# A switch feed-forward that scatters expert outputs to token order instead of gathering them

## The chip, the cores and the metric

The kernel runs on one core of one Trainium2 chip. The metric is the device time of one execution in microseconds (us). TensorE (PE) multiplies matrices, VectorE (DVE), ScalarE (ACT) and GpSimd (POOL) do elementwise work, SyncE (SP) only issues transfers. Indirect transfers, whose rows go to or come from computed row numbers, are issued by POOL; plain ones here by SP and ACT.

## The reference

The input x has 32 sequences of 128 tokens of 128 features (float32). Four layers follow, each a cross-attention and a feed-forward, each added to x with a gate `tanh(g)`. The change touches only the feed-forward of the last layer, a mixture with one expert per token:

```
xt = layernorm(x).reshape(1, 4096, 128)
probs = softmax(xt @ router_w)               # 8 experts
gate, idx = max(probs), argmax(probs)        # one expert per token
pos = place of the token among those of its expert, in token order
dispatch = one_hot(idx) * one_hot(pos, 512)  # a token past place 512 is dropped
h = relu(expert_inputs @ w1[e] + b1[e])      # 128 -> 512
y = h @ w2[e] + b2[e]                        # 512 -> 128
x = x + tanh(g_ffn[3]) * gate * y            # dropped tokens get nothing
```

## The kernel before

The residual x lies in SBUF as `x_res`, 128 partitions (the place s in a sequence) by 32 sequences b of 128 features. Token number b*128+s is thus column block b of partition s. Each sublayer is a block of five programs, one per engine, ordered by semaphores. A block ends when all engines have drained; then its semaphores are cleared and a barrier of all engines follows (`sublayer`, L55).

`switch_ffn` (the block of L2398) runs through these stages:

- **Norm and routing scores.** Eight groups of four sequences: DVE computes statistics and the normalised `xn`, POOL the inverse root (L146), PE transposes and multiplies by the router. At the same time SP fills the table `rows_in` in DRAM (4096 slots, eight experts by 512, and 4096 rows of overflow) with zeros (L2437), from a tile that POOL has set.
- **Routing.** DVE alone, with two matmuls between, works out a slot `dest` for each token, and `gidx` for the way back (L2592 to L2654).
- **Dispatch.** POOL issues 32 indirect scatters, one per sequence, each of 128 rows of 512 bytes from `xn` to `rows_in` (L2556). A scatter waits for the one four before it.
- **Experts.** SP waits for all scatters and loads eight times 512 rows (`rows`, L2441). PE transposes them, multiplies by w1 (L2470) and by w3, which holds the reference's w2 (L2478); ACT applies relu; DVE adds b2 into `rows` (L2658, semaphore `y`); SP stores each expert's result to `rows_out` (L2446).
- **Way back.** When all eight stores have landed, POOL issues 32 indirect gathers, one per sequence, from `rows_out` into `xn` (L2564), in four lanes again. DVE multiplies each by the token's weight and adds it to x (L2665).

After the block of `switch_ffn` and its barrier a last block stores the whole of x with one transfer of 2048 KB (L2884, waited for at L2881).

Of the kernel before, what the change touches and what calls it, by code (L numbers as in the profile page):

```python
# [2373 lines left out]
@sublayer  # L2374
def switch_ffn(nc, ctx, m, weights):

# [10 lines left out]
    GROUP = 4  # L2387
    NORM = 4
    s = semaphores(nc, ctx, "f3", "zero init stats mv var_eps rstd sub0 xn xt_ps xt r_ps r mx sub exp den gate eq key kmax idx "
                   "oh cnt_ps pre excl pos sel place base over tok alt1 alt dest gidx wt wtg iota tri one in0 in1 in2 in3 in4 "  # L2390
                   "in5 in6 in7 xet_ps xet up_ps h y_ps y out sc0 sc1 sc2 sc3 g0 g1 g2 g3 x")
    expert_in = [s.in0, s.in1, s.in2, s.in3, s.in4, s.in5, s.in6, s.in7]
    scattered = [s.sc0, s.sc1, s.sc2, s.sc3]
    gathered = [s.g0, s.g1, s.g2, s.g3]
    rows_in = nc.dram_tensor("f3_rows_in", (E * CAP + B * S, D), F32, kind="Internal").ap()
    rows_out = nc.dram_tensor("f3_rows_out", (E * CAP, D), F32, kind="Internal").ap()

    with ExitStack() as mem:  # L2398
        def sb(name, shape, dt=F32):
            return mem.enter_context(nc.sbuf_tensor("f3_" + name, shape, dt))  # L2400

        wr, w1, w3, b1, b2 = weights.wr, weights.w1, weights.w3, weights.b1, weights.b2
        zeros = sb("zeros", [128, 8 * D])
        tri = sb("tri", [S, S])
# [4 lines left out]
        var_eps, rstd = sb("var", [S, B]), sb("rstd", [S, B])  # L2409
        xn = sb("xn", [S, B, D])  # L2410
        xt = [sb(f"xt{k}", [D, GROUP, S]) for k in range(2)]
        r, sub, eq, key, oh = (sb(n, [S, B, E]) for n in ("r", "sub", "eq", "key", "oh"))
        cum = [sb(f"cum{k}", [S, B, E]) for k in range(2)]
        pos, sel = sb("pos", [S, B, E]), sb("sel", [S, B, E])
        mx, den, gate, kmax, idx, place, base, over, alt1, alt, dest_f, gidx_f, keep, wt, wtg = (
            sb(n, [S, B]) for n in ("mx", "den", "gate", "kmax", "idx", "place", "base", "over", "alt1", "alt", "destf",
                                    "gidxf", "keep", "wt", "wtg"))
        dest, gidx = sb("dest", [S, B], U32), sb("gidx", [S, B], U32)
        rows = sb("rows", [128, E, TILES * D])
        xet = [sb(f"xet{k}", [D, CAP]) for k in range(2)]  # L2420
# [9 lines left out]
        @block.sync  # L2430
        def _(sp):
            if 6 not in PHASES:
                weights.load(sp)
            sp.wait_ge(s.zero, 1)
            empty = rows_in[0:E * CAP, :].rearrange("(p r) d -> p (r d)", p=128)
            for i in range(4):
                sp.dma_start(empty[:, 8 * D * i:8 * D * (i + 1)], zeros[:]).then_inc(s.init, 16)  # L2437
            for l in range(4):
                sp.wait_ge(scattered[l], 16 * (B // 4))
            for e in range(E):  # L2440
                sp.dma_start(rows[:, e, :].rearrange("p (k d) -> p k d", d=D),  # L2441
                             rows_in[CAP * e:CAP * (e + 1), :].rearrange("(k p) d -> p k d", p=128)
                             ).then_inc(expert_in[e], 16)
            for e in range(E):
                sp.wait_ge(s.y, e + 1)
                sp.dma_start(rows_out[CAP * e:CAP * (e + 1), :].rearrange("(k p) d -> p k d", p=128),  # L2446
                             rows[:, e, :].rearrange("p (k d) -> p k d", d=D)).then_inc(s.out, 16)
            sp.wait_ge(s.out, 16 * E)

# [7 lines left out]
        def inputs(pe, e):  # L2457
            pe.wait_ge(expert_in[e], 16)
            if e >= 2:
                pe.wait_ge(s.xet, e - 1)  # L2460
            for k in range(TILES):
                mm = pe.transpose(tp[:, e % 2, 128 * k:128 * k + 128], rows[:, e, D * k:D * k + D], m.ident[:])  # L2462
            mm.then_inc(s.xet_ps, 1)
# [73 lines left out]
        @block.gpsimd  # L2537
        def _(pool):
            pool.memset(zeros[:], 0.0).then_inc(s.zero, 1)
            pool.iota(experts[:], [[1, E]], base=0, channel_multiplier=0, allow_small_or_imprecise_dtypes=True  # L2540
                      ).then_inc(s.iota, 1)
            pool.iota(token[:], [[S, B]], base=0, channel_multiplier=1, allow_small_or_imprecise_dtypes=True
                      ).then_inc(s.iota, 1)
            pool.memset(ones[:], 1.0).then_inc(s.one, 1)
            pool.wait_ge(s.one, 1)
            pool.affine_select(tri[:], ones[:], [[1, S]], ALU.is_ge, 0.0, 0, -1).then_inc(s.tri, 1)
            for i in range(B // NORM):
                part = slice(NORM * i, NORM * i + NORM)
                pool.wait_ge(s.var_eps, i + 1)
                inverse_root(pool, rstd[:, part], var_eps[:, part], m, s.rstd)  # L2550
            pool.wait_ge(s.init, 64)
            pool.wait_ge(s.dest, 1)
            for b in range(B):
                if b >= 4:
                    pool.wait_ge(scattered[b % 4], 16 * (b // 4))
                pool.indirect_dma_start(rows_in, bass.IndirectOffsetOnAxis(ap=dest[:, b:b + 1], axis=0), xn[:, b, :], None  # L2556
                                        ).then_inc(scattered[b % 4], 16)
            pool.wait_ge(s.out, 16 * E)
            for l in range(4):
                pool.wait_ge(scattered[l], 16 * (B // 4))  # L2560
            for b in range(B):
                if b >= 4:
                    pool.wait_ge(gathered[b % 4], 16 * (b // 4))
                pool.indirect_dma_start(xn[:, b, :], None, rows_out, bass.IndirectOffsetOnAxis(ap=gidx[:, b:b + 1], axis=0)  # L2564
                                        ).then_inc(gathered[b % 4], 16)

        @block.vector
        def _(dve):
# [48 lines left out]
            while step < B:  # L2617
# [21 lines left out]
                                     ).then_inc(s.alt1, 1)  # L2639
            dve.tensor_scalar(gidx_f[:], base[:], -1.0, float(E * CAP - 1), ALU.add, ALU.min).then_inc(s.gidx, 1)  # L2640
            dve.wait_ge(s.alt1, 1)
# [4 lines left out]
            dve.wait_ge(s.alt, 2)  # L2646
            dve.wait_ge(s.gidx, 1)
            dve.tensor_copy(gidx[:], gidx_f[:])
            dve.tensor_copy(dest[:], dest_f[:]).then_inc(s.dest, 1)
# [3 lines left out]
            dve.wait_ge(s.wt, 1)  # L2653
            dve.tensor_scalar(wtg[:], wt[:], m.tg[:, 7:8], None, ALU.mult).then_inc(s.wtg, 1)  # L2654
            dve.wait_ge(weights.rest, 64)
            for e in range(E):
                dve.wait_ge(s.y_ps, e + 1)
                dve.tensor_tensor(rows[:, e, :].rearrange("p (k d) -> p k d", d=D),  # L2658
                                  yps[:, e % 2, :].rearrange("p (k d) -> p k d", d=D),
                                  b2[:, D * e:D * e + D].unsqueeze(1).broadcast_to([128, TILES, D]), ALU.add  # L2660
                                  ).then_inc(s.y, 1)
            dve.wait_ge(s.wtg, 1)
            for b in range(B):
                dve.wait_ge(gathered[b % 4], 16 * (b // 4 + 1))
                dve.scalar_tensor_tensor(xb[:, b, :], xn[:, b, :], wtg[:, b:b + 1], xb[:, b, :], ALU.mult, ALU.add  # L2665
                                         ).then_inc(s.x, 1)
# [31 lines left out]

def run_phases(nc, ctx, m, io):

# [32 lines left out]
    with ExitStack() as mem:  # L2733
        if 7 in PHASES:
            f3 = weights_of(nc, mem, "f3w", (
                ("wr", [D, E], io["L3_ffn_router_w"]),
                ("w1", [D, E, 4, 128], io["L3_ffn_w1"].rearrange("d e (c p) -> d e c p", p=128)),
                ("w3", [128, E, 4, D], io["L3_ffn_w2"].rearrange("e (c p) n -> p e c n", p=128)),
                ("b1", [128, E, 4], io["L3_ffn_b1"]),
                ("b2", [128, E * D], io["L3_ffn_b2"].rearrange("e d -> (e d)").partition_broadcast(128))))  # L2740
            m.load_next = f3.load
        if 6 in PHASES:
            l3_attention(nc, m, Names(bq=io["L3_xattn_bq"], bk=io["L3_xattn_bk"]))
        if 7 in PHASES:
            switch_ffn(nc, m, f3)

def bass_flamingo_gated_stack(nc, io, out):
    with ExitStack() as ctx:
# [128 lines left out]

        run_phases(nc, ctx, m, io)

        with nc.Block() as block:  # L2881
            @block.sync
            def _(sp):
                sp.dma_start(out.rearrange("b s d -> s b d"), m.x[:].rearrange("p (b d) -> p b d", d=D)  # L2884
                             ).then_inc(m.s_out, 16)
                sp.wait_ge(m.s_out, 16)

# [21 lines left out]
```

## Time and profile before

| what | value |
|---|---|
| three runs, median (lowest to highest) | 2800.3 us (2795.37 to 2803.54) |
| the profiled execution's own time | 2799.59 us |
| its span, first to last instruction | 2797.8 us |
| mean granted TensorE clock | 0.923 of full speed |
| PE / DVE / ACT / POOL busy over the span | 85% / 58% / 43% / 22% |
| software DMA queue (POOL's): packets, MB | 2048, 4.20 |

Shares are means over the whole kernel, more than nine tenths of which the change doesn't touch. The stage that it touches begins at 2593.2 us of the span. All times of instructions below count from the span's start; the profiled execution's own time is 1.8 us longer than its span.

### The profile page before, as it was taken

The page shows a single profiled execution, that of the slowest core. Times are in us where ns is not written, and L with a number is a line of the kernel's source. Part 1 is how long each engine was busy: PE and PEld are TensorE (multiplying, and loading weights), DVE is VectorE, ACT ScalarE, POOL GpSimd, SP SyncE. Part 2 cuts the span into 40 slices and gives each one's busy share as a digit, 9 for nine tenths or more (in the row PEclk, how much of TensorE's full clock was granted, in tenths as well). Part 3 has the DMA queues.
Part 4 walks back from the last instruction along what each step waited for, and adds up shares of the span by engine and source line. Part 5 has one row for each costly group of instructions (what it writes and reads, how often), then busy time and mean ns, then how long its engine had stood idle before and what let it go on. Part 6 is the DMA issues. An engine that isn't in the chain of part 4 may idle for free. (4 is left out here: it accounts for less than half of the span.)

```text
span 2797.8 us, 52034 instructions
## 1 busy us (share of the span) xinstructions
PE 2391.1 (85%) x20366; PEld 1687.8 (60%) x20366; DVE 1622.5 (58%) x4391; ACT 1212.4 (43%) x2434; POOL 609.2 (22%) x756
## 2 busy tenths in 40 slices
PE   4999999589999999998999998999998456888371
PEld 2777777467787777776566664666666223565351
DVE  4999999655555655547556653444543773544401
ACT  3676677355443555436333321333333572344030
POOL 2444434200000000004000004222221234120414
PEclk9999999799999999999899998999999557999586
DMA  2000000200000000010000000000000002000122
GB/s 84 4 3 3 2 3 1 100 9 1 0 0 0 0 0 0 0 36 10 1 0 0 0 1 12 2 2 2 2 2 2 1 0 69 2 2 2 48 62 71
DMA packets 34127, 37.54 MB, mean 13 GB/s; under 512 B 5024, under 2 KB 27968, under 8 KB 33344
## 3 DMA queue, kind: packets, MB, share of 16 engines
q1 hardware_dynamic: 26256, 22.59, 2.5%
q10 hardware_dynamic: 5680, 8.75, 1.0%
q0 software_dynamic: 2048, 4.20, 0.5%
q8 instruction: 101, 1.65, 0.3%
q14 instruction: 42, 0.34, 0.0%
HBM read 27.14 MB, written 8.39 MB: 13 GB/s over the span
## 5 line engine op out<-in xcount | busy, mean ns | idle before, releaser
L146 POOL TENSOR_TENSOR f_rstd<-f_var,minus_half 128x1 f32<-128x1 f32 (+1 forms) x136 | 80.0, 606 | 946.2 <-DVE f_var L128 759.3
L1662 DVE TENSOR_REDUCE a_low<-a_s 128x4 f32<-128x820 f32 x128 | 129.4, 1011 | 224.0 <-PE a_s L1382 224.0
L829 DVE SCALAR_TENSOR_TENSOR f_hh<-f_ps,f_bu,f_hg 128x256 f32<-128x256 f32 x256 | 112.1, 480 | 151.5 <-ACT f_hg L691 151.5
L691 ACT ACTIVATE f_hg<-f_ps,f_bg 128x256 f32<-128x256 f32 x256 | 107.5, 471 | 210.2 <-PE f_ps L614 210.1
L1129 ACT ACTIVATE f_silu<-f_up 128x512 f32<-128x512 f32 x128 | 76.5, 597 | 228.1 <-PE f_up L1077 227.9
L1205 DVE TENSOR_TENSOR f_hid<-f_silu,f_up 128x512 f32<-128x512 f32 x128 | 88.0, 688 | 108.8 <-ACT f_silu L1129 106.8
L614 PE MATMUL f_ps<-f_sl_all,f_wg 128*128 128x256 f32 x512 | 137.2, 390 | 5.7 <-DVE f_hh L829 5.7
L1086 PEld LDWEIGHTS f_y<-f1w_w,f_hid 128*128 128x128 f32 x1024 | 123.1, 192 | 26.8 <-issue 26.8
L1076 PE MATMUL f_up<-f_xt,f1w_w 128*128 128x512 f32 x256 | 133.9, 605 | 2.9 <-DVE f_hid L1205 2.8
L1077 PE MATMUL f_up<-f_xt,f1w_w 128*128 128x512 f32 x256 | 131.6, 596 | 0.0
L614 PE MATMUL f_ps<-f_sl_all,f_wu 128*128 128x256 f32 x512 | 131.4, 379 | 0.0
L1382 PE MATMUL a_s<-a_km,a_qt 32*128 32x154 f32 (+1 forms) x1024 | 128.5, 368 | 0.0
L1621 POOL TENSOR_SCALAR_AFFINE_SELECT a_ptx<-a_ptx 128x1024 f32<-128x1024 f32 x64 | 68.4, 1093 | 265.9 <-ACT a_ptx L1515 265.9
L628 PE MATMUL f_ps<-f_wd,f_hh 128*64 128x128 f32 x2048 | 125.9, 276 | 0.0
L1086 PE MATMUL f_y<-f1w_w,f_hid 128*128 128x128 f32 x1024 | 123.4, 275 | 0.0
L628 PEld LDWEIGHTS f_ps<-f_wd,f_hh 128*64 128x64 f32 x2048 | 110.5, 137 | 19.5 <-issue 18.6
L2116 DVE TENSOR_REDUCE a_low<-a_s 128x8 f32<-128x616 f32 x64 | 51.1, 798 | 102.4 <-PE a_s L1842 102.4
L614 PEld LDWEIGHTS f_ps<-f_sl_all,f_wg 128*128 128x128 f32 x512 | 92.0, 189 | 27.0 <-DVE f_hh L829 17.1
L1515 ACT ACTIVATE a_ptc<-a_t 77x1024 f32<-77x1024 f32 x64 | 61.8, 1015 | 107.4 <-PE a_t L1405 107.3
L614 PEld LDWEIGHTS f_ps<-f_sl_all,f_wu 128*128 128x128 f32 x512 | 97.3, 190 | 13.2
L146 POOL TENSOR_TENSOR a_rstd<-a_var,minus_half 128x1 f32<-128x1 f32 x64 | 35.3, 552 | 315.5 <-DVE a_var L114 315.4
L664 ACT ACTIVATE f_t_all<-f_ps,f_tneg 128x128 f32<-128x128 f32 x256 | 89.6, 455 | 26.4 <-DVE f_tneg L786 26.4
(449 smaller groups left out, 5907.2 us busy)
## 6 DMA issues: line engine op xcount, KB each, us to landing
f1w_w<-in_L_ffn_W ACTq DMA_DIRECT2D x3, 1024.0 KB, 7.2
f_wg<-in_L_ffn_Wg SPq DMA_DIRECT2D x1, 2048.0 KB, 8.9
f_wu<-in_L_ffn_Wu SPq DMA_DIRECT2D x1, 2048.0 KB, 13.3
f3w_w<-in_L_ffn_w ACTq DMA_DIRECT2D x1, 2048.0 KB, 8.2
f_rows_in<-f_zeros SPq DMA_DIRECT2D x4, 512.0 KB, 4.4
f_rows<-f_rows_in SPq DMA_DIRECT2D x8, 256.0 KB, 5.2
f_rows_out<-f_rows SPq DMA_DIRECT2D x8, 256.0 KB, 2.3
out_x<-x_res SPq DMA_DIRECT2D x1, 2048.0 KB, 8.7
```

The source lines that it names most:

```text
L146: pool.tensor_tensor(out, in_, m.minus_half[0:in_.shape[0], 0:n], ALU.pow).then_inc(done, 1)
L614: mm = pe.matmul(out[:, c, :], w[:, e, 128 * c:128 * c + 128], rhs, start=True, stop=True)
L628: mm = pe.matmul(eo_ps[k][64 * half:64 * half + 64, l, :], hh[e % 4][:, c, SE * l:SE * l + SE], wd[:, e, c, :], start=(c == 0), stop=(c == 1))
L664: ex = act.activation(lane[l].t[:, c, :], ps[l][:, c // 4, c % 4 * S:c % 4 * S + S], ACT.Exp, bias=lane[l].tneg[:, c:c + 1], accum_out=lan ...
L691: ge = act.activation(hg[e % 2][:, c, :], gate_ps[e % 2][:, c, :], ACT.Gelu, bias=bg[:, e, c:c + 1])
L829: mul = dve.scalar_tensor_tensor(hh[e % 4][:, c, :], up_ps[k][:, c, :], bu[:, e, c:c + 1], hg[k][:, c, :], ALU.add, ALU.mult)
L1076: pe.matmul(up[:, 2 * k, :], w1[:, e, c, :], xt[parity][:], start=True, stop=True)
L1077: pe.matmul(up[:, 2 * k + 1, :], w2[:, e, c, :], xt[parity][:], start=True, stop=True).then_inc(s.up_ps, 1)
L1086: mm = pe.matmul(yps[:, e % 2, D * l:D * l + D], hid[(e * FC + c) % NH][:, S * l:S * l + S], w3[:, e, c, :], start=(c == 0), stop=(c == FC ...
L1205: dve.tensor_tensor(hid[(e * FC + c) % NH][:], silu[c][:], up[:, 2 * c + 1, :], ALU.mult).then_inc(s.h, 1)
L1382: mm = pe.matmul(out[k][:, :, part], qt[n % 2][row, st, l, :], km[n % 2][row, l, st, :, part], start=False, stop=last)
L1662: dve.tensor_reduce(low_g, s_ps[:, :, 0:2 * SK].rearrange("p g (j n) -> p g j n", j=PAIR), AX.X, ALU.max, negate=True).then_inc(s.mx, 1)
```

## The change

A row of `rows_in` grows from 128 to 129 numbers: the last is its token's number. It is written once into the new tile `row`, beside `xn`. Empty slots carry numbers from 4096 up, so that each has a row of its own. The fill tile `empty` is set in four parts between the inverse roots; four fills go to `rows_in`, and four more zero the token part of `rows_out`, which now has 8192 rows. After the loads of the experts' rows DVE converts the number column to `slot_token`. When an expert's bias is added POOL scatters its 512 rows to token order with four indirect transfers. SP waits for all 32 of these, loads the result back into `xn` with eight plain transfers of four sequences, and stores each four sequences of x as soon as DVE has added them. `gidx`, the eight stores of expert outputs, the 32 gathers and the last block go away.

```diff
-    rows_in = nc.dram_tensor("f3_rows_in", (E * CAP + B * S, D), F32, kind="Internal").ap()
-    rows_out = nc.dram_tensor("f3_rows_out", (E * CAP, D), F32, kind="Internal").ap()
+    rows_in = nc.dram_tensor("f3_rows_in", (E * CAP + B * S, D + 1), F32, kind="Internal").ap()
+    rows_out = nc.dram_tensor("f3_rows_out", (B * S + E * CAP, D), F32, kind="Internal").ap()
...
+        row = sb("row", [S, B, D + 1])
+        xn = row[:, :, 0:D]
...
-            sp.wait_ge(s.zero, 1)
-            empty = rows_in[0:E * CAP, :].rearrange("(p r) d -> p (r d)", p=128)
+            slots = rows_in[0:E * CAP, :].rearrange("(p r) d -> p r d", p=128)
+            tokens = rows_out[0:B * S, :].rearrange("(p r) d -> p r d", p=128)
             for i in range(4):
-                sp.dma_start(empty[:, 8 * D * i:8 * D * (i + 1)], zeros[:]).then_inc(s.init, 16)
+                sp.wait_ge(s.zero, i + 2)
+                sp.dma_start(slots[:, 8 * i:8 * (i + 1), :], empty[:, 8 * i:8 * (i + 1), :]).then_inc(s.init, 16)
+            for i in range(4):
+                sp.dma_start(tokens[:, 8 * i:8 * (i + 1), :], empty[:, 8 * i:8 * (i + 1), 0:D]).then_inc(s.init, 16)
             for l in range(4):
                 sp.wait_ge(scattered[l], 16 * (B // 4))
             for e in range(E):
-                sp.dma_start(rows[:, e, :].rearrange("p (k d) -> p k d", d=D),
-                             rows_in[CAP * e:CAP * (e + 1), :].rearrange("(k p) d -> p k d", p=128)
+                sp.dma_start(rows[:, e, :, :], rows_in[CAP * e:CAP * (e + 1), :].rearrange("(k p) d -> p k d", p=128)
                              ).then_inc(expert_in[e], 16)
-            for e in range(E):
-                sp.wait_ge(s.y, e + 1)
-                sp.dma_start(rows_out[CAP * e:CAP * (e + 1), :].rearrange("(k p) d -> p k d", p=128),
-                             rows[:, e, :].rearrange("p (k d) -> p k d", d=D)).then_inc(s.out, 16)
-            sp.wait_ge(s.out, 16 * E)
+            for l in range(4):
+                sp.wait_ge(placed[l], 16 * (E * TILES // 4))
+            own = rows_out[0:B * S, :].rearrange("(b s) d -> s b d", s=S)
+            for g in range(B // GROUP):
+                part = slice(GROUP * g, GROUP * (g + 1))
+                sp.dma_start(xn[:, part, :], own[:, part, :]).then_inc(back[g], 16)
+            result = out.rearrange("b s d -> s b d")
+            for g in range(B // GROUP):
+                part = slice(GROUP * g, GROUP * (g + 1))
+                sp.wait_ge(s.x, GROUP * (g + 1))
+                sp.dma_start(result[:, part, :], m.x[:].rearrange("p (b d) -> p b d", d=D)[:, part, :]).then_inc(m.s_out, 16)
+            sp.wait_ge(m.s_out, 16 * (B // GROUP))
...
-            pool.memset(zeros[:], 0.0).then_inc(s.zero, 1)
+            pool.iota(empty[:, :, D], [[1, B]], base=B * S, channel_multiplier=B, allow_small_or_imprecise_dtypes=True
+                      ).then_inc(s.zero, 1)
...
+            pool.iota(row[:, :, D], [[S, B]], base=0, channel_multiplier=1, allow_small_or_imprecise_dtypes=True
+                      ).then_inc(s.iota, 1)
...
                 inverse_root(pool, rstd[:, part], var_eps[:, part], m, s.rstd)
-            pool.wait_ge(s.init, 64)
+                if i < 4:
+                    pool.memset(empty[:, 8 * i:8 * (i + 1), 0:D], 0.0).then_inc(s.zero, 1)
+            pool.wait_ge(s.init, 128)
+            pool.wait_ge(s.iota, 3)
             pool.wait_ge(s.dest, 1)
...
-                pool.indirect_dma_start(rows_in, bass.IndirectOffsetOnAxis(ap=dest[:, b:b + 1], axis=0), xn[:, b, :], None
+                pool.indirect_dma_start(rows_in, bass.IndirectOffsetOnAxis(ap=dest[:, b:b + 1], axis=0), row[:, b, :], None
                                         ).then_inc(scattered[b % 4], 16)
-            pool.wait_ge(s.out, 16 * E)
-            for l in range(4):
-                pool.wait_ge(scattered[l], 16 * (B // 4))
-            for b in range(B):
-                if b >= 4:
-                    pool.wait_ge(gathered[b % 4], 16 * (b // 4))
-                pool.indirect_dma_start(xn[:, b, :], None, rows_out, bass.IndirectOffsetOnAxis(ap=gidx[:, b:b + 1], axis=0)
-                                        ).then_inc(gathered[b % 4], 16)
+            pool.wait_ge(s.slot_token, E)
+            for e in range(E):
+                pool.wait_ge(s.y, e + 1)
+                for k in range(TILES):
+                    if e:
+                        pool.wait_ge(placed[k], 16 * e)
+                    pool.indirect_dma_start(rows_out, bass.IndirectOffsetOnAxis(ap=slot_token[:, e, k:k + 1], axis=0),
+                                            rows[:, e, k, 0:D], None).then_inc(placed[k], 16)
...
-            dve.tensor_scalar(gidx_f[:], base[:], -1.0, float(E * CAP - 1), ALU.add, ALU.min).then_inc(s.gidx, 1)
...
-            dve.wait_ge(s.gidx, 1)
-            dve.tensor_copy(gidx[:], gidx_f[:])
...
+            for e in range(E):
+                dve.wait_ge(expert_in[e], 16)
+                dve.tensor_copy(slot_token[:, e, :], rows[:, e, :, D]).then_inc(s.slot_token, 1)
...
-                dve.wait_ge(gathered[b % 4], 16 * (b // 4 + 1))
+                dve.wait_ge(back[b // GROUP], 16)
...
-        with nc.Block() as block:
-            @block.sync
-            def _(sp):
-                sp.dma_start(out.rearrange("b s d -> s b d"), m.x[:].rearrange("p (b d) -> p b d", d=D)
-                             ).then_inc(m.s_out, 16)
-                sp.wait_ge(m.s_out, 16)
```

## Rows read from the trace of the kernel before

**Rows 1.** Windows of four stretches: length, busy us by engine, clock, DMA share, GB/s

```profile
2631.50:2674.00 42.50, 0.00 (x0) 0.00 (x0) 0.24 (x1) 0.00 (x0) 30.92 (x32) 0.50 0.15 50
...
2677.00:2739.50 62.50, 62.43 (x352) 45.40 (x352) 4.88 (x8) 26.57 (x40) 0.00 (x0) 0.96 0.20 55
...
2742.70:2784.20 41.50, 0.00 (x0) 0.00 (x0) 11.01 (x32) 0.00 (x0) 30.23 (x32) 0.51 0.20 51
2784.20:2797.80 13.60, 0.00 (x0) 0.00 (x0) 0.23 (x1) 0.00 (x0) 0.00 (x0) 0.50 0.54 154
```

**Rows 2.** Chain of work that ended last, last sublayer: start us, us, what

```profile
2631.42 0.84 issue
...
2671.67 2.22 DMA f_rows_in<-f_xn,f_dest
...
2673.97 2.84 DMA f_rows<-f_rows_in
...
2739.47 0.70 DVE f_rows L2658
2740.19 2.27 DMA f_rows_out<-f_rows
2742.47 0.26 issue
...
2781.47 2.59 DMA f_xn<-f_rows_out,f_gidx
2784.08 0.35 DVE x_res L2665
```

**Rows 3.** Tile f_xn: count, ns min/median/max, first and last start us, forms

```profile
L2556 POOL DMA_INDIRECT f_rows_in<-f_xn,f_dest x32: 954/958/1237, 2632.3 to 2671.7; - x32
L2564 POOL DMA_INDIRECT f_xn<-f_rows_out,f_gidx x32: 940/944/981, 2742.7 to 2781.5; - x32
L2665 DVE SCALAR_TENSOR_TENSOR x_res<-f_xn,f_wtg,x_res x32: 350/352/353, 2745.7 to 2784.1; 128x128 f32<-128x128 f32 x32
```

**Rows 4.** Tile f_rows: loads, bias adds, and its transfers' time to landing

```profile
L2441 SPq DMA_DIRECT2D f_rows<-f_rows_in x8: 370/507/1372, 2674.0 to 2678.0; - x8
L2658 DVE TENSOR_TENSOR f_rows<-f_y,f3w_b x8: 691/692/694, 2691.7 to 2739.5; 128x512 f32<-128x512 f32 x8
...
DMA to landing us min/median/max: 2.3/2.6/6.1
```

**Rows 5.** Timeline, DVE, the bias add of the seventh expert

```profile
2735.90 0.69 DVE L2658 TENSOR_TENSOR f_rows<-f_y,f3w_b 128x512 f32<-128x512 f32 x1 [6.32 <-PE f_y L2478]
```

**Rows 6.** Lines of the block ends and of the last store

```profile
L2398 POOLq DRAIN x1: 8718/8718/8718, 2779.0 to 2779.0; - x1
...
L2398 SPq EVENT_SEMAPHORE x1: 17/17/17, 2787.9 to 2787.9; - x1
...
L55 SPq EVENT_SEMAPHORE  x2: 17/17/17, 2593.1 to 2788.7; - x2
...
L2884 SPq DMA_DIRECT2D out_x<-x_res x1: 378/378/378, 2788.8 to 2788.8; - x1
...
L2881 SPq COMPARE_BRANCH x1: 38/38/38, 2797.5 to 2797.5; - x1
```

**Rows 7.** DMA issues: engine, count, KB each, median us to landing

```profile
f_rows_in<-f_zeros SPq DMA_DIRECT2D x4, 512.0 KB, 4.4
...
out_x<-x_res SPq DMA_DIRECT2D x1, 2048.0 KB, 8.7
```

**Rows 8.** Timeline: POOL and DVE instructions near those that the change touches

```profile
2593.17 0.95 POOL L2539 MEMSET f_zeros<- 128x1024 f32 x1 [80.50 <-POOLq L55]
...
2602.06 1.38 POOL L146 TENSOR_TENSOR f_rstd<-f_var,minus_half 128x4 f32<-128x4 f32 x1 [1.22 <-DVE f_var L2585]
...
2630.53 0.18 DVE L2640 TENSOR_SCALAR f_gidxf<-f_base 128x32 f32<-128x32 f32 x1
...
2631.10 0.18 DVE L2648 CAST f_gidx<-f_gidxf 128x32 uint32<-128x32 f32 x1
```

More of the change, by code:

```diff
@@ L2374, in switch_ffn @@
 @sublayer
-def switch_ffn(nc, ctx, m, weights):
+def switch_ffn(nc, ctx, m, weights, out):
     E, F = 8, 512
@@ L2389, in switch_ffn @@
     s = semaphores(nc, ctx, "f3", "zero init stats mv var_eps rstd sub0 xn xt_ps xt r_ps r mx sub exp den gate eq key kmax idx "
-                   "oh cnt_ps pre excl pos sel place base over tok alt1 alt dest gidx wt wtg iota tri one in0 in1 in2 in3 in4 "
-                   "in5 in6 in7 xet_ps xet up_ps h y_ps y out sc0 sc1 sc2 sc3 g0 g1 g2 g3 x")
+                   "oh cnt_ps pre excl pos sel place base over tok alt1 alt dest wt wtg iota tri one in0 in1 in2 in3 in4 "
+                   "in5 in6 in7 xet_ps xet up_ps h y_ps y slot_token sc0 sc1 sc2 sc3 pl0 pl1 pl2 pl3 bk0 bk1 bk2 bk3 bk4 bk5 bk6 bk7 x")
     expert_in = [s.in0, s.in1, s.in2, s.in3, s.in4, s.in5, s.in6, s.in7]
     scattered = [s.sc0, s.sc1, s.sc2, s.sc3]
-    gathered = [s.g0, s.g1, s.g2, s.g3]
-    rows_in = nc.dram_tensor("f3_rows_in", (E * CAP + B * S, D), F32, kind="Internal").ap()
-    rows_out = nc.dram_tensor("f3_rows_out", (E * CAP, D), F32, kind="Internal").ap()
+    placed = [s.pl0, s.pl1, s.pl2, s.pl3]
+    back = [s.bk0, s.bk1, s.bk2, s.bk3, s.bk4, s.bk5, s.bk6, s.bk7]
+    rows_in = nc.dram_tensor("f3_rows_in", (E * CAP + B * S, D + 1), F32, kind="Internal").ap()
+    rows_out = nc.dram_tensor("f3_rows_out", (B * S + E * CAP, D), F32, kind="Internal").ap()
     with ExitStack() as mem:
@@ L2402, in switch_ffn @@
         wr, w1, w3, b1, b2 = weights.wr, weights.w1, weights.w3, weights.b1, weights.b2
-        zeros = sb("zeros", [128, 8 * D])
+        empty = sb("empty", [128, B, D + 1])
         tri = sb("tri", [S, S])
@@ L2409, in switch_ffn @@
         var_eps, rstd = sb("var", [S, B]), sb("rstd", [S, B])
-        xn = sb("xn", [S, B, D])
+        row = sb("row", [S, B, D + 1])
+        xn = row[:, :, 0:D]
         xt = [sb(f"xt{k}", [D, GROUP, S]) for k in range(2)]
@@ L2414, in switch_ffn @@
         pos, sel = sb("pos", [S, B, E]), sb("sel", [S, B, E])
-        mx, den, gate, kmax, idx, place, base, over, alt1, alt, dest_f, gidx_f, keep, wt, wtg = (
+        mx, den, gate, kmax, idx, place, base, over, alt1, alt, dest_f, keep, wt, wtg = (
             sb(n, [S, B]) for n in ("mx", "den", "gate", "kmax", "idx", "place", "base", "over", "alt1", "alt", "destf",
-                                    "gidxf", "keep", "wt", "wtg"))
-        dest, gidx = sb("dest", [S, B], U32), sb("gidx", [S, B], U32)
-        rows = sb("rows", [128, E, TILES * D])
+                                    "keep", "wt", "wtg"))
+        dest, slot_token = sb("dest", [S, B], U32), sb("slot_token", [128, E, TILES], U32)
+        rows = sb("rows", [128, E, TILES, D + 1])
         xet = [sb(f"xet{k}", [D, CAP]) for k in range(2)]
@@ L2461, in inputs @@
             for k in range(TILES):
-                mm = pe.transpose(tp[:, e % 2, 128 * k:128 * k + 128], rows[:, e, D * k:D * k + D], m.ident[:])
+                mm = pe.transpose(tp[:, e % 2, 128 * k:128 * k + 128], rows[:, e, k, 0:D], m.ident[:])
             mm.then_inc(s.xet_ps, 1)
@@ L2657, in _ @@
                 dve.wait_ge(s.y_ps, e + 1)
-                dve.tensor_tensor(rows[:, e, :].rearrange("p (k d) -> p k d", d=D),
+                dve.tensor_tensor(rows[:, e, :, 0:D],
                                   yps[:, e % 2, :].rearrange("p (k d) -> p k d", d=D),
@@ L2696, in weights_of, with run_phases @@
     return Names(load=load, first=first, rest=rest, **tiles)
-def run_phases(nc, ctx, m, io):
+def run_phases(nc, ctx, m, io, out):
     ios = Names(ctx=io["ctx_1024"])
@@ L2744, in run_phases @@
         if 7 in PHASES:
-            switch_ffn(nc, m, f3)
+            switch_ffn(nc, m, f3, out)
 def bass_flamingo_gated_stack(nc, io, out):
@@ L2877, in _ @@
                 dve.tensor_scalar(m.maskneg[:], m.mask[:], NEG, None, ALU.mult).then_inc(setup.vec, 1)
-        run_phases(nc, ctx, m, io)
-        with nc.Block() as block:
-            @block.sync
-            def _(sp):
-                sp.dma_start(out.rearrange("b s d -> s b d"), m.x[:].rearrange("p (b d) -> p b d", d=D)
-                             ).then_inc(m.s_out, 16)
-                sp.wait_ge(m.s_out, 16)
+        run_phases(nc, ctx, m, io, out)
 def kernel(**inputs):
```

## The prediction

> **What bounds the kernel now.** I read the windows of the last sublayer first, to see which engine works in each stretch [rows 1]. Two stretches stand out: in both POOL alone is busy, about 31 of 42.5 us and 30 of 41.5 us, and its work is the 32 scatters and the 32 gathers. Between them lies the stretch of the experts, 62.5 us in which PE is busy without a gap and POOL does nothing. The reader should see that idle POOL: it is the room into which the change puts work.
>
> Then the chain of waits that ended last [rows 2] tells whether those stretches are on the path, and they are: destinations ready, 0.84 us until POOL starts, scatters, 2.22 us landing, 2.84 us for the first expert's load, experts, last bias add, 2.27 us of store, gathers, the last DVE add, which ends at 2784.43. The tile's own rows [rows 3] give the pace: 958 ns busy per scatter and 39.4 us between the first and the last start, 1.27 us each (31 steps); 38.8 us and 1.25 us for the gathers. The adds follow at 0.35 us each, so the gathers set that pace, not DVE.
>
> Last, the block ends [rows 6]. DVE is done at 2784.43, but POOL's drain began at 2779.0 and took 8.72 us, so the block ended at 2787.7, 5.3 us after POOL's last gather was issued (2781.47 + 0.94). Then 0.8 us for the semaphores and the barrier, the store of x from 2788.8 with 8.7 us to landing [rows 7], and 0.3 us to the end.
>
> **The change, part by part.** I count from y(7), the end of the last bias add (2740.17 [rows 2]), and treat first what lies ahead of it.
>
> *Fills and POOL's start.* The one memset of 0.95 us (1024 elements) becomes four, each behind an inverse root [rows 8]. Per group POOL then needs 1.38 + 0.95 = 2.33 us, and DVE feeds it every 2.6 us; a root is used one group later, so even a memset of 1.3 us in its strided form is covered. The fourth ends near 2604.5. Behind it on SP stand one fill and four zeroings of 512 KB; priced at 4.4 us and, for pieces of 512 bytes, at the whole 8.7 us of the 2 MB store [rows 7], they land by 2618. Queued behind POOL's wait for them is the first scatter, due at 2632: 14 us of cover. Cost 0; without the cover it would be what they are late. Two more small iotas of POOL sit under the first statistics, also 0.
>
> *Routing.* The two gidx instructions go [rows 8], each 0.18 us with its neighbours overlapping by half: 0.2 us gained.
>
> *Dispatch with rows of 516 bytes.* No row shows an indirect transfer with such a row. Below, it costs nothing: still 128 rows, and scatter and gather cost POOL the same (958 and 944 ns), so its time seems to go with the number of rows. Above, each row becomes two pieces (512 + 4 bytes) and POOL's 958 ns doubles: 32 x 0.96 = 30.7 us. The two rows that I have are at the lower end, and I take 0. A landing somewhat slower costs only once, and the wait four back leaves 5 us for 2.2.
>
> *Expert loads.* The first load took 2.84 us, and the eight landed within 10.1 us (the last issued at 2678.0 and 6.1 us to landing [rows 4]). With rows of 516 bytes the first may be unchanged, or carry twice the pieces, which by the spacing of the eight landings ((10.1 - 2.84) / 7 = 1.04 us) is some 1 us more. I take 0.2. The later loads are covered: expert 7's rows are wanted about 50 us later. 
>
> *slot_token.* Eight DVE copies of 4 numbers, some 0.2 us each, wait for the loads, the last landing at 2684.1. Queued behind them is the first bias add at 2691.7 [rows 4]: 7 us of cover, cost 0. POOL waits for them with nothing queued that could start earlier.
>
> *Scatters during the experts.* Bias adds come every 7.37 us (from 2691.7 [rows 4] to the seventh at 2735.9 [rows 5], six steps), except the last, 3.57 us after the seventh. Four scatters take 4 x 1.27 = 5.1 us, so POOL keeps up through expert 5. Expert 6's begin 0.26 to 0.89 us after its add ends at 2736.6 (the wake-ups after the stores and after dest [rows 2, 3]); I take 0.5. Thus the first of the last eight starts at -3.1 us counted from y(7), the eighth 7 x 1.27 later at +5.8, and it lands at +8.0 with 2.22 us. The old store of expert outputs, 2.27 us, and all 32 gathers are gone from the path.
>
> *Plain loads back.* Eight transfers of 256 KB with pieces of 512 bytes, the very shape of the experts' loads before: issued from +8.0, first landing 2.84 us later, last 10.1 us later, at +18.1. DVE adds as they land: four adds at about 0.28 us (0.35 less the overlap) against 1.04 us between landings, so the last add ends near +19.3.
>
> *Stores in eight parts.* SP issues all loads first (5.4 us from first to last), then the stores, each of them behind its four adds. Loads and stores use the same transfer engines: the 2 MB store kept them busy for 0.54 x 13.6 = 7.3 us [rows 1]. Lower bound: they overlap fully with the loads, and only the last part, 2.27 us like an expert's store, follows the adds: +21.6. Upper bound: nothing overlaps, +19.3 + 8.7 = +28.0. I take the case in which the stores queue right behind the loads without a pause. Then the part of the 8.7 us in which the engines were not busy, 8.7 - 7.3 = 1.4 us, is paid once and not again: +18.1 + 7.3 = +25.4. This is nearest to the rows, because the loads, 2.1 MB in 10.1 us with their own start in it, leave the engines little idle time to fill.
>
> *End.* 0.35 us from landing to block end, and 0.8 us for semaphores and barrier, which now stand behind the store instead of ahead of it: +26.6. POOL's drain, 5.3 us behind its last scatter, would end at +12, covered by the loads.
>
> **Sum.** Before, y(7) to the end of the span is 2797.8 - 2740.17 = 57.6 us; after, 26.6: 31.0 us gained. With 0.2 gained in routing and 0.2 lost in the first load it stays 31.0. The profiled execution's own time, 2799.6, becomes 2768.6; it lies 0.7 us under the median of the runs, so against that median I would say 2769.3, and forecast 2768.6. Its own range, from the bounds of the stores (-3.8 and +2.6), of the wake-up and the first load (about 1 us) and of the runs' spread of 4 us: 2761 to 2776.
>
> **Rivals.**
>
> *POOL pays for the odd row (slower or level).* If POOL's cost went with pieces, dispatch would take up to 30.7 us more, leaving 2799. It decides at 31.0 / 32 = 0.97 us more per scatter, a pitch of 2.24 us: above that the kernel is slower than before, at a pitch of 2.6 us by 12 us (2811). Against it: equal prices of scatter and gather. For it: no row with a length that isn't a power of two. Half-way, 0.4 us each, would give 2781. Chances: half-way 0.05, level 0.03, slower 0.04.
>
> *Each transfer pays its fixed time in turn.* If the sixteen parts ran one after another, eight loads at 2.84 and eight stores at 2.27 us are 40.9 us instead of 17.4 from +8.0: 2792, within 0.3% of before. Against it: the eight expert loads landed 1.04 us apart though each alone needs 2.84. The Trainium skill (DMA: Bandwidth & Descriptors, Rules for kernel authors) asks for 1 MiB or more per transfer, which speaks against cutting the output into eight; the landings here don't agree with a cost in series. Chance 0.03.
>
> *The scatters don't hide.* If POOL's pitch beside busy PE, ACT and DVE rose over 1.84 us (7.37 / 4), it would fall behind; at 2.2 us the 32 end at 2692.5 + 70.4 + 2.2 = 2765, 17 us later than I have it: 2786. Against it: the gathers kept 1.25 us beside DVE's adds. Chance 0.03.
>
> *Loads and stores overlap fully.* The lower bound above, 2764.8; inside the forecast's own range.
>
> **Numbers.** The forecast has 0.82, with the overlap inside it. Runs of this kernel spread over 0.3%, 8.4 us, about what can be told from no change. Faster: 0.82 + 0.05 + 0.03 = 0.90; within: 0.03 + 0.03 = 0.06; slower 0.04. The range 2761 to 2780 leaves out the rivals above it and some of the forecast's own edge, about 0.18.
>
> **What the new profile would show.** Dispatch scatters still 0.96 us at a pitch of 1.27; PE's first expert transpose at 2677 within 0.5; scatters of rows_out in groups of four between bias adds, the last one starting 5 to 6 us after the last add; eight loads landing about 1 us apart; DMA busy throughout the last 16 us; the POOL drain over before the last load. Wrong would be: a scatter pitch over 1.5 us in either place, stores that begin only after the last add, or a gap between the zeroing and the first scatter.

## The result, and the profile after

Four runs of the changed kernel have a median of 2768.68 us (2761.57 to 2771.19), four of the kernel before 2797.84 us (2792.44 to 2803.54): a ratio of 0.9879, 95% interval 0.9862 to 0.9896. The forecast was 2768.6.

The runs of one kernel spread by 6 to 13 us, and once by 16. The work ahead of the change is part of it: the last sublayer started at 2593.2 us of the span in the profile before and at 2595.2 after, and in the profiles of the experiments anywhere from 2586.7 to 2602.5. So below I mostly compare the **stage**, from DVE's first statistics of the last feed-forward to the end of the span. Before it is 2797.8 - 2593.2 = 204.6 us, after it is 2766.7 - 2595.2 = 171.5 us: 33.1 us less. The profiled executions' own times, 2799.59 and 2768.39, differ by 31.2, since the stage began 2.0 us later.

Windows of the changed kernel (length; busy us and count of PE, PEld, DVE, ACT, POOL; granted clock as a share of 2.4 GHz; DMA share, which adds up the time of all packets and so can exceed 1; GB/s): dispatch, experts, last scatters, and the way back with the stores.

```profile
2633.30:2675.90 42.60, 0.00 (x0) 0.00 (x0) 0.27 (x2) 0.00 (x0) 30.92 (x32) 0.50 0.15 50
2678.90:2741.30 62.40, 61.67 (x352) 45.21 (x352) 6.79 (x16) 26.57 (x40) 25.63 (x27) 0.97 0.18 54
2741.30:2749.20 7.90, 0.00 (x0) 0.00 (x0) 0.02 (x1) 0.00 (x0) 4.99 (x6) 0.67 0.15 50
2749.20:2766.70 17.50, 0.00 (x0) 0.00 (x0) 8.65 (x32) 0.00 (x0) 0.00 (x0) 0.50 0.85 240
```

Against [rows 1]: dispatch is what it was. In the experts POOL, idle before, is now busy for 25.6 us, and PE is none the slower. The 41.5 us of gathers and the 13.6 us behind them have become 7.9 and 17.5.

The end of its chain of waits (start us, us, what), to be laid beside [rows 2]:

```profile
2675.93 2.86 DMA f_rows<-f_rows_in
...
2737.06 0.70 DVE f_rows L2675
...
2738.03 2.21 DMA f_rows_out<-f_rows,f_slot_token
...
2746.86 2.26 DMA f_rows_out<-f_rows,f_slot_token
...
2750.70 5.35 DMA f_row<-f_rows_out
...
2756.07 5.34 DVE x_res L2682 x20
```

The chain no longer passes through the eighth expert: it runs from the seventh expert's bias add through POOL's last eight scatters, then the loads and the adds.

The groups of the transfers (count; ns min/median/max; first and last start), for [rows 3] and [rows 4]:

```profile
L2573 POOL DMA_INDIRECT f_rows_in<-f_row,f_dest x32: 954/958/1237, 2634.2 to 2673.6; - x32
...
L2581 POOL DMA_INDIRECT f_rows_out<-f_rows,f_slot_token x32: 952/958/961, 2694.4 to 2746.9; - x32
...
L2675 DVE TENSOR_TENSOR f_rows<-f_y,f3w_b x8: 691/692/692, 2692.9 to 2740.6; 128x512 f32<-128x512 f32 x8
...
L2453 SPq DMA_DIRECT2D f_row<-f_rows_out x8: 360/508/2102, 2749.2 to 2753.1; - x8
...
L2458 SPq DMA_DIRECT2D out_x<-x_res x8: 394/725/1087, 2755.3 to 2761.4; - x8
```

A dispatch scatter with rows of 516 bytes takes POOL 958 ns, as with 512, and the last scatter of expert outputs starts 2746.86 - 2741.32 = 5.5 us after the last bias add. The block end, for [rows 6]:

```profile
L2399 POOLq DRAIN x1: 9032/9032/9032, 2744.1 to 2744.1; - x1
...
L2399 SPq DRAIN x1: 7/7/7, 2765.6 to 2765.6; - x1
```

POOL's drain ends at 2753.1, 5.3 us behind its last scatter (2746.86 + 0.96), and SP, which waits for the stores, now comes last.

### The profile page after: what moved, and what is told of

It reads as the page before. It is cut to its first block and busy times, and to the rows that moved or that the text cites. A ratio compares the mean times of both kernels' runs of the same rounds, so it can differ in the third digit from the quotient of the medians.

```text
span 2766.7 us, 51976 instructions
## 1 busy us (share of the span) xinstructions
PE 2385.1 (86%) x20291; PEld 1689.7 (61%) x20366; DVE 1620.8 (59%) x4397; ACT 1212.7 (44%) x2434; POOL 612.3 (22%) x761
## 3 DMA queue, kind: packets, MB, share of 16 engines
q0 software_dynamic: 2048, 4.21, 0.5%
```

## The experiments

In all of them the stage and the tail (end of the last bias add to end of the span) are read from the profile of that kernel. Before: tail 57.6 us; changed: 25.4.

**One store.** The eight partial stores become one behind the last add.

```diff
-            for g in range(B // GROUP):
-                part = slice(GROUP * g, GROUP * (g + 1))
-                sp.wait_ge(s.x, GROUP * (g + 1))
-                sp.dma_start(result[:, part, :], m.x[:].rearrange("p (b d) -> p b d", d=D)[:, part, :]).then_inc(m.s_out, 16)
-            sp.wait_ge(m.s_out, 16 * (B // GROUP))
+            sp.wait_ge(s.x, B)
+            sp.dma_start(result, m.x[:].rearrange("p (b d) -> p b d", d=D)).then_inc(m.s_out, 16)
+            sp.wait_ge(m.s_out, 16)
```

> Undoes one part of the change: x is stored with one transfer of 2048 KB after the last add, inside the same block. My theory: the eight partial stores ran while the adds went on, and that is worth what they hide. In the changed kernel the last bias add is followed by the last DVE add 20.1 us later and by the end of the span 25.4 us later. Here the store starts after the last add and takes 8.7 us to landing, then 1.3 us of block end: end of the span 30.1 us after the last bias add, so about 4.7 us slower than the changed kernel, some 2773 us. Rival: sixteen transfers of 256 KB pay a fixed time each, and one large store makes up for its late start: no slower than the changed kernel, end of the span at most 26 us after the last bias add.

Measured: tail 2769.9 - 2740.5 = 29.4 us, 4.0 longer than with parts; stage 176.5; median 2771.69 us, ratio to before 0.9904 (0.9888 to 0.9921). The parts pay, and the rival falls.

**Late scatter.** The hiding alone is undone.

```diff
+            pool.wait_ge(s.y, E)
             for e in range(E):
-                pool.wait_ge(s.y, e + 1)
                 for k in range(TILES):
```

> Undoes the hiding alone: POOL waits for all eight bias adds before the first of its 32 expert scatters; all else is as in the changed kernel. My theory: the hiding is the gain. 31 starts at 1.26 us and a landing of 2.2 us put the last landing 41.6 us after the last bias add and not 7.8, so about 34 us slower than the changed kernel, near 2802 us, slower than or level with the kernel before, although the gathers are gone. Rival: the gain comes from what replaced the gathers' adds and the last block, and the scatters beside the experts cost the experts something: then this kernel loses clearly less than 34 us, and the stretch from the first expert transpose to the last bias add (62.4 us in the changed kernel) becomes shorter by 1 us or more.

Measured: 2801.65 us, ratio to before 1.0002 (0.9991 to 1.0013); tail 2803.4 - 2744.6 = 58.8, 33.4 longer than in the changed kernel. From the first expert transpose (2682.2) to the last bias add it is 62.4 us with POOL idle, and 62.4 with POOL at work: the scatters cost the experts nothing. The experts' window of this run, to be laid beside the second one above:

```profile
2682.20:2744.60 62.40, 61.65 (x352) 45.19 (x352) 6.78 (x16) 26.56 (x40) 0.00 (x0) 0.97 0.10 27
```

Scattering instead of gathering is worth nothing by itself: this tail is 1.2 us longer than the one before, although it has the stores in parts. The place of the scatters under the experts is worth 33.4 us.

**Gathers with stores in parts.** The kernel before, with one part of the change: no last block, but the eight stores as in the change, each behind its four adds.

```diff
             sp.wait_ge(s.out, 16 * E)
+            result = out.rearrange("b s d -> s b d")
+            for g in range(B // GROUP):
+                part = slice(GROUP * g, GROUP * (g + 1))
+                sp.wait_ge(s.x, GROUP * (g + 1))
+                sp.dma_start(result[:, part, :], m.x[:].rearrange("p (b d) -> p b d", d=D)[:, part, :]).then_inc(m.s_out, 16)
+            sp.wait_ge(m.s_out, 16 * (B // GROUP))
...
```

> One part of the change alone: the kernel before, with its gathers, but x stored in eight parts inside the block of the last feed-forward, each after its four adds, and no last block. My theory: seven parts land under the gathers and the last 2.3 us after the last add; the block end is then set by POOL's drain, 5.3 us behind its last gather, and 0.9 us of semaphores and barrier follow. End of the span 4.4 us after the last add, where it is 13.4 us in the kernel before: 9 us faster than before, about 2789 us. Rival: the stores of 256 KB get into the way of the gathers, whose pitch rises from 1.25 us to 1.4 or more, and half or more of the 9 us is lost again.

Measured: tail 2797.5 - 2748.9 = 48.6 us, 9.0 shorter than before; median 2796.84, ratio 0.9973 (0.9962 to 0.9985). The gathers' pitch stayed at 1.25 us. Its gathers and its drain:

```profile
L2570 POOL DMA_INDIRECT f_xn<-f_rows_out,f_gidx x32: 941/945/987, 2751.4 to 2790.2; - x32
```

```profile
L2398 POOLq DRAIN x1: 8738/8738/8738, 2787.7 to 2787.7; - x1
```

The drain ends at 2796.4, 5.3 us behind the last gather, and the span 1.1 us after it: the drain, not the store, set this end. So 9.0 of the 32.2 us by which the change shortens the tail (57.6 to 25.4) need no scatter at all. With its stores in parts too, late scatter is 10.2 us longer than this kernel: the loads back stand behind its scatters.

**Stores from ACT.** The same eight stores stand in ACT's program, behind its last relu, and not in SP's.

```diff
-                sp.wait_ge(s.x, GROUP * (g + 1))
-                sp.dma_start(result[:, part, :], m.x[:].rearrange("p (b d) -> p b d", d=D)[:, part, :]).then_inc(m.s_out, 16)
...
+                act.wait_ge(s.x, GROUP * (g + 1))
+                act.dma_start(result[:, part, :], m.x[:].rearrange("p (b d) -> p b d", d=D)[:, part, :]).then_inc(m.s_out, 16)
```

> The changed kernel with the eight partial stores issued by ACT, so that they don't stand behind the eight loads in SP's queue. My theory: at the end the transfer engines themselves are the limit (busy nearly all of the 15 us in which 4.2 MB are loaded and stored), so the order of issue hardly matters: within 1.5 us of the changed kernel, 25.4 us from the last bias add to the end of the span becoming 24 to 26. Rival: SP's queue is the limit, since it issues loads for 6 us before the first store: stores then start 3 us earlier and the end comes 2 to 3 us earlier.

Measured: tail 25.0 us, 0.4 shorter; stage 171.4; median 2770.66, ratio 0.9887 (0.9872 to 0.9902). The first store was issued 12.0 us behind the last bias add and not 14.0, and little came of it: SP's order of issue isn't the limit.

**Half rows.** What a scatter's price goes with. The tokens of partitions 64 to 127 never reach the experts, so only the scatters are read here.

```diff
-                pool.indirect_dma_start(rows_in, bass.IndirectOffsetOnAxis(ap=dest[:, b:b + 1], axis=0), row[:, b, :], None
+                pool.indirect_dma_start(rows_in, bass.IndirectOffsetOnAxis(ap=dest[0:64, b:b + 1], axis=0), row[0:64, b, :], None
```

> The changed kernel, but each dispatch scatter moves only the first 64 of its 128 rows; the tokens of the other 64 partitions are left out of the experts, so this measures only the price of a scatter. Theory of the prediction: POOL's time goes with the number of rows, so a scatter takes 0.48 us busy and a pitch of 0.78 us, and the first expert's load comes 15 us earlier. Rival: a scatter has a price of its own whatever it moves, busy stays near 0.96 us and the pitch at 1.26 us. A part of both would lie between.

Measured, its dispatch scatters:

```profile
L2573 POOL DMA_INDIRECT f_rows_in<-f_row,f_dest x32: 895/895/1163, 2633.1 to 2670.6; - x32
```

895 ns for 64 rows against 958 for 128: 1 ns for each row left out. If that went on to no row at all, some 0.83 us would be left (an estimate; fewer than 64 rows weren't run). The first expert's load came 2.1 us earlier, where the theory has 15. Most of the price is the instruction's, and the theory of the prediction falls.

**Add into the output.** A row also carries the weight, x is stored to the output early, and the scatters add to it.

```diff
-                    pool.indirect_dma_start(rows_out, bass.IndirectOffsetOnAxis(ap=slot_token[:, e, k:k + 1], axis=0),
-                                            rows[:, e, k, 0:D], None).then_inc(placed[k], 16)
+                    pool.indirect_dma_start(flat_out, bass.IndirectOffsetOnAxis(ap=slot_token[:, e, k:k + 1], axis=0),
+                                            rows[:, e, k, 0:D], None, bounds_check=B * S - 1, oob_is_err=False,
+                                            compute_op=ALU.add).then_inc(placed[k], 16)
...
+                dve.tensor_tensor(rows[:, e, :, 0:D], rows[:, e, :, 0:D],
+                                  rows[:, e, :, D + 1].unsqueeze(2).broadcast_to([128, TILES, D]), ALU.mult).then_inc(s.y, 1)
```

> A version that goes on from the change: a row carries its token's weight too (130 numbers), x is stored to the output during the norm stage in place of the zeroing, DVE multiplies an expert's rows by their weights after the bias, and POOL's scatters add into the output itself and skip empty slots. The eight loads back, the 32 adds and the eight stores at the end go away. My theory: an adding scatter costs POOL what a plain one does and lands in about 2.2 us; the last one lands 8.4 us after the last bias add, and 1.3 us of block end follow: end of the span 9.7 us after the last bias add and not 25.4, about 15 us faster than the changed kernel, near 2754 us. Rival: adding makes POOL or the transfer dearer (a read and a write per row); above a pitch of 1.84 us the scatters fall behind the experts, and at 2.2 us the end comes about 22 us after the last bias add: 3 us faster at most.

Measured: stage 166.5 us, 5.0 shorter than the changed kernel; median 2764.44, ratio to before 0.9863 (0.9848 to 0.9878). POOL's group in it (busy us, mean ns; idle before, releasers):

```profile
L2570 POOL DMA_INDIRECT out_x<-f_rows,f_slot_token x32 | 50.1, 1565 | 30.5 <-DVE f_rows L2667 21.0 <-issue 8.2 <-DMA out_x<-f_rows,f_slot_token 1.2
```

1.57 us a scatter: the rival held, in part. At a pitch of 1.86 us POOL fell just behind, as the prediction's third rival has it for 1.84, and the last one landed 15.0 us behind the last bias add and not 8.4. The end of the span came 19.9 us behind it and not 9.7: with the loads and stores gone nothing covered POOL's drain, which ended at 2765.8, 3.7 us after that landing.

**Check only.** Which of the two new things was dear.

```diff
-                                            rows[:, e, k, 0:D], None).then_inc(placed[k], 16)
+                                            rows[:, e, k, 0:D], None, bounds_check=B * S - 1, oob_is_err=False
+                                            ).then_inc(placed[k], 16)
```

> In the version that adds into the output a scatter took POOL 1.55 us and not 0.96, so that its 32 scatters fell behind the experts. Two things were new in it: the adding, and the skipping of empty slots by a bound on the row number. Here the changed kernel's plain scatters of expert outputs get the bound alone (rows of empty slots are not written, which nobody reads). If the adding made it dear: 0.96 us as before, and the end as in the changed kernel, 25.4 us after the last bias add. If the bound did: 1.55 us, a pitch of 1.86 us, which just fails to keep up with an expert's 7.4 us, and the end about 10 us later, 35 us after the last bias add.

Measured:

```profile
L2581 POOL DMA_INDIRECT f_rows_out<-f_rows,f_slot_token x32: 982/983/994, 2696.6 to 2749.7; - x32
```

983 ns with the bound, 958 without; stage 171.3. The adding costs the other 0.58 us; the output as the target isn't what costs it, as x in the row, below, scatters there with the same bound for 983 ns.

**Routing in halves.** The changed kernel with the routing of L2609 to L2663 as a function of 16 sequences, called twice; the core of it:

```diff
+            count(0)
             router(pe, B // GROUP - 1)
...
+            count(1)
...
+                if b == B // 2:
+                    pool.wait_ge(s.dest, 2)
...
+            def route(h):
+                nonlocal pre
+                hb, n = slice(H * h, H * (h + 1)), h + 1
+                dve.wait_ge(s.r_ps, B // GROUP // 2 * n)
...
+            route(0)
+            route(1)
```

> The changed kernel with the routing made in two halves of 16 sequences: DVE routes the first half as soon as its own norm work is done, while PE still makes the last scores, and POOL begins to scatter it; the second half is routed under these scatters. My theory: what bounds the stretch is POOL's 32 scatters at 1.26 us, and they begin some 8 us earlier: first scatter 31 us after the block's first statistics and not 39, load of the first expert 8 us earlier, about 8 us faster, near 2761 us. Rival: the second half's routing comes late, or the extra DVE and PE work (some 25 instructions) pushes the first scatter back, and less than 3 us is left.

Measured: first scatter 31.4 us after the first statistics (38.9 in the changed kernel), load of the first expert 73.2 us (80.7), stage 165.1 us against 171.5; median 2764.29, ratio to before 0.9872 (0.9855 to 0.9888). The theory held for the loads, which came 7.5 us earlier. In the chain the first eight w1 matmuls then took 5.62 us against 4.49, so that 6.4 us were left of it. By the runs' medians alone the gain couldn't have been told.

**Both**, routing in halves and add into the output together:

> The two versions together: halves of the routing, and adding scatters into the output. The stretches are apart, so the gains should add up: 15 + 8 = 23 us faster than the changed kernel, near 2746 us. Rival: some of one gain is given back in the other's stretch; then the sum is short by 3 us or more.

Measured: stage 159.2 us, 12.3 shorter than the changed kernel, where the parts gave 5.0 and 6.4; they add up, to less than the 23 that were forecast, since the adding was dear and POOL's drain again ended last (at 2755.9 of 2757.0). Median 2757.86, ratio to before 0.9841 (0.9825 to 0.9856).

**x in the row.** With the halves, and with finished rows that are scattered, not added:

```diff
+                    dve.scalar_tensor_tensor(rows[:, e, k, 0:D], yps[:, e % 2, D * k:D * k + D], rows[:, e, k, 2 * D + 1:2 * D + 2],
+                                             rows[:, e, k, D:2 * D], ALU.mult, ALU.add).then_inc(s.y, 1)
...
+                    pool.indirect_dma_start(flat_out, bass.IndirectOffsetOnAxis(ap=slot_token[:, e, k:k + 1], axis=0),
+                                            rows[:, e, k, 0:D], None, bounds_check=B * S - 1, oob_is_err=False).then_inc(placed[k], 16)
```

> The version with the routing in halves, but a row carries the token's x and weight too (258 numbers, 1032 bytes), and DVE makes the finished row x + weight * (y + b2), so that a plain scatter with a bound on the row number writes it to the output: no adding, no loads back, no stores. Four DVE instructions per expert let POOL start after the first. If the adding was what made the scatters dear: pitch 1.26 us, the last one lands about 8 us after PE's last matmul, end of the span near 9.5 us after it where the changed kernel needs 26; with the 8 us from the halves some 24 us faster than the changed kernel, near 2745 us. If the bound was: a pitch of 1.86 us, and the end about 19 us after PE's last matmul, as in the version with both, near 2757 us. Dispatch with rows twice as long: still 0.96 us a scatter, if the price is the instruction's; 1.0 us or more, if bytes count.

Measured: median 2750.74, ratio to before 0.9821 (0.9803 to 0.9840), the fastest of all; stage 154.7, 16.8 shorter than the changed kernel. Its transfers and its drain:

```profile
L2576 POOL DMA_INDIRECT f_rows_in<-f_row,f_dest x32: 956/960/1244, 2625.6 to 2665.1; - x32
```

```profile
L2585 POOL DMA_INDIRECT out_x<-f_rows,f_slot_token x32: 980/983/994, 2688.4 to 2741.5; - x32
```

```profile
L2398 POOLq DRAIN x1: 8572/8572/8572, 2739.2 to 2739.2; - x1
```

Rows of 1032 bytes cost POOL 960 ns. The last scatter landed 9 us after PE's last matmul (2734.8), but the end came 14.1 and not 9.5 us after it. POOL's drain took until 2747.8, 5.3 us behind the last scatter, and 4 us of the gain went to it. My expectation had left it out, though the prediction had named it: with the loads and stores gone its cover was gone too. Most of the rest that is missing from the 24 us forecast is the first expert's load, whose rows are twice as long here (4.78 us against 2.86), and the first w1 matmuls (5.53 us against 4.49).

## Why the prediction was right

Counted from the last bias add, as the prediction did, forecast and measured:

| step | forecast | measured |
|---|---|---|
| dest ready, against before | 0.2 us earlier | 37.99 against 38.16 us after the first statistics |
| dispatch scatter, 516-byte rows | 958 ns | 958 ns |
| first expert load | 2.84 + 0.2 us | 2.86 us |
| eighth of the last scatters starts, lands | +5.8, +8.0 | +5.5, +7.8 |
| last DVE add ends | +19.3 | +20.1 |
| POOL's drain ends | +12 | +11.8 |
| last store landed | +25.4 | about +24.0 |
| end of the span | +26.6 | +25.4 |

**The mechanism** held where the experiments reached it: the gain hangs on the scatters' place under the experts (late scatter gives it all back), storing in eight parts is worth 4.0 us of it (one store), and SP's queue doesn't limit the end (stores from ACT). The terms put at nothing had their cover: the last zeroing landed at 2616.4, 17.8 us ahead of the first scatter, and the last slot_token copy ended 6.6 us ahead of the first bias add. One sign missed as it was written: PE's first expert transpose started at 2678.9 and not within 0.5 us of 2677, since the stage began 2.0 us later; counted from the first statistics it is 83.7 us in both kernels.

**One reason was wrong, though its result was right.** The step "its time seems to go with the number of rows" put the odd row at 0. Half rows shows that with half the rows a scatter still costs 0.895 us, and x in the row that it costs 0.96 us with rows of twice the bytes. The odd row is free because POOL's price hardly depends on how many rows or bytes are moved; that also does away with the rival of the dear row.

**Two terms were mis-sized, in opposite directions.** The last add came 0.8 us later, though the last load landed at +18.2, as forecast: after twelve adds DVE waited once more, and the twenty others then ran back to back at 0.267 us from 2756.07, 1.07 us for four, when the loads were no longer the limit. The prediction's own figures say as much: four adds at 0.28 us take 1.12 us, more than the 1.04 between landings, so 32 adds from the first landing at +10.8 end at +19.8 and not at +19.3. The stores landed 1.4 us earlier, of which 1.2 are left at the end of the span. I had priced them at the rate of the single store, 7.3 us; at 331 GB/s 2.1 MB take 6.3 (an estimate). In the windows of the one-store kernel and of the changed one the transfers run at 291 and at 330 GB/s; in the second the last loads run along until 2759.5, and from 2759.6 to 2764.0 the stores alone make 331:

```profile
2761.00:2768.00 7.00, 0.00 (x0) 0.00 (x0) 0.00 (x0) 0.00 (x0) 0.00 (x0) 0.50 1.01 291
```

```profile
2757.30:2764.00 6.70, 0.00 (x0) 0.00 (x0) 4.11 (x16) 0.00 (x0) 0.00 (x0) 0.50 1.14 330
```

So the rule of the Trainium skill (DMA: Bandwidth & Descriptors, Rules for kernel authors) on 1 MiB or more per transfer didn't hold for these queued transfers: eight of 256 KB moved their bytes faster than one of 2048 KB. The rule of the Trainium skill on pieces that don't start at a boundary (same page, How a descriptor splits into AXI transactions) would, by the prediction's estimate, have made the first load about 0.4 us longer. The first load grew by 0.02 us, from 2.84 to 2.86, and the eight together by 0.4 (the last issued at 2680.4 with 6.0 us to landing, 10.5 us in all against 10.1), which nobody waits for.

**What the sum didn't have.** The experts took 62.4 us and not 63.2: the first eight w1 matmuls took 4.49 us after and 5.31 before.

```profile
2680.86 4.49 PE f_up L2481 x8
```

```profile
2678.89 5.31 PE f_up L2470 x8
```

In the dispatch stretch, where PE stood still, the granted clock was 0.50 (the 1.2 GHz level), and it rises to 1.00 (2.4 GHz) while these first matmuls run, sooner or later: about 3.7 us after the first expert transpose in the changed kernel and 5.3 us in the one before. This 0.8 us isn't the change's: these matmuls took 4.51 us in gathers with parts, which keeps the gathers, and 5.71 in half rows and 5.62 with the halves, which scatter. Why the rise comes sooner or later stays open. The 0.8 us and the 1.2 us of the stores are the 2 us by which the stage beat the forecast (33.1 against 31.0); the later start of the stage took them back. That the profiled time came within 0.2 us of the figure is luck; what the record supports is the sum to within some 2 us.

## What to carry to other kernels

Look for the stretch in which the engine that issues transfers one by one is idle, and move its work there; what it does there cost nearly the same per instruction here, scatter or gather (958 and 944 ns). Before building on a price "per row" or "per byte", halve one and double the other: here most of the price was the instruction's. A drain or a landing that a change hides doesn't go away, and it is the next thing on the path when the cover is taken too, as POOL's drain was with add into the output and with x in the row.

## What the runs showed of the hardware that was not expected

- An indirect transfer from POOL takes 895 ns for 64 rows, 958 for 128, 960 with rows of 1032 bytes, 983 with a bound on the row number, 1565 with adding and the bound.
- POOL's drain ended 5.3 us (5.25 to 5.35) behind its last indirect transfer in all twelve kernels, and it held up the end of the last sublayer's block in five of them: before, gathers with parts, add into the output, both, x in the row.
- Eight stores of 256 KB ran at 331 GB/s and one of 2048 KB, with pieces of the same size, at 291. Why wasn't tried further.
